# Between two batches of an attention and expert kernel: earlier statistics, an earlier square, and a page pass in two parts

## The edit

It has three parts. The statistics of group 5 (`whole_group_stats`) are computed at the end of batch 0, ahead of the last `x1_factors` (the last reciprocal), instead of ahead of tile 16's `sums`. On ACT, `squares` of tile 16 stands ahead of `root` of group 5. The first page pass is written anew: where the pass did two rows of 8 columns one after the other, it now does 16 columns in one instruction, without the additions of a count that is zero there, and it is cut in two: `first_page_chunks` (11 counts of `s_pg`) where the page pass was, behind `normal_qk` of tile 16, and `first_page_rows` (7 counts, up to 18) behind `low_qk` of tile 16, which is after `sums`, statistics and `normal_qk` of tile 17.

```diff
--- before.py
+++ after.py
@@ -153,6 +153,7 @@
         gs, prank, pge, prow = (scratch(i * MT * NE, (MT, NE)) for i in range(4))
         pz, pdn, pon, pdd, pup = (scratch(4 * MT * NE + i * NE, (NE,)) for i in range(5))
         prowf = scratch(4 * MT * NE + 5 * NE, (MT,))
+        pz2, pq2, po2 = (scratch(4 * MT * NE + 5 * NE + MT + i * 2 * NE, (2, NE)) for i in range(3))
         LATE = NSL - 2 * EARLY
         MARKS = (len(PASSES) + 1) * NE
         v32 = v_mm[:, :, :].rearrange("p a c -> p (a c)").bitcast(f32)
@@ -168,9 +169,10 @@
         ones16, before16 = (sb(n, [P, P], f16) for n in ("ones16", "before16"))
         tid = sb("tid", [P, NB * NT], u32)
         absent = e_x[:, :, :].rearrange("p s n -> p (s n)")[:, 0:2 * RW].bitcast(u32)
-        zero8 = sb("zero8", [P, NE], f32)
+        zero8 = sb("zero8", [P, 2 * NE], f32)
         chunk_id = sb("chunk_id", [1, NSL], f32)
-        cnt, chk, old, full = (sb(n, [P, 2, NE], f32) for n in ("cnt", "chk", "old", "full"))
+        cnt, old, full = (sb(n, [P, 2, NE], f32) for n in ("cnt", "old", "full"))
+        chk = sb("chk", [P, 3, NE], f32)
         inc = sb("inc", [P, len(PASSES) + 2, NE], f32)
         rowat = sb("rowat", [P, NB * NT], u32)
         eoff = sb("eoff", [1, NSL], u32)
@@ -670,9 +672,9 @@
                     g = b * NG + gi
                     for t in range(TG):
                         n, at = g * TG + t, gi * TG + t
+                        squares(n, at, t)
                         if first and t == 0 and b:
                             root(g + 1)
-                        squares(n, at, t)
                         if not (first and t < 1):
                             high_qk(n - 1, t - 1)
                         norms(n)
@@ -1040,8 +1042,6 @@
                     g = b * NG + gi
                     for t in range(TG):
                         n, at = g * TG + t, gi * TG + t
-                        if first and t == 0 and b:
-                            whole_group_stats(g + 1, gi + 1)
                         sums(n, at, t)
                         if first and t == 0 and b:
                             normal_factors(g + 1)
@@ -1053,14 +1053,14 @@
                             group_aggregates(g + 2)
                         if n >= 2:
                             normal_qk(n, t)
-                        if first and t == 0:
-                            for p, (pb, ga, gb) in enumerate(PASSES):
-                                if pb == b - 1 and gb == NG:
-                                    page(p)
+                        if first and t == 0 and b:
+                            first_page_chunks()
                         if n == 1:
                             gate_of_output()
                         if not (first and t < 1):
                             low_qk(n - 1, at - 1, t - 1)
+                        if first and t == 1 and b:
+                            first_page_rows()
                         if t == 2 and not last:
                             low_y(g + 1)
                         if t == 2 and gi + 2 < NG:
@@ -1263,22 +1263,13 @@
                     nt = (gb - ga) * TG
                     n = p * PAGE
                     r_, g_, w_ = prank[:, 0:nt, :], pge[:, 0:nt, :], prow[:, 0:nt, :]
-                    c0, c1, k0, k1, o0, o1, f0, f1 = (a[:, (p + i) % 2, :] for a in (cnt, chk, old, full) for i in (0, 1))
+                    c0, c1, o0, o1, f0, f1 = (a[:, (p + i) % 2, :] for a in (cnt, old, full) for i in (0, 1))
+                    k0, k1 = (chk[:, 1 + (p + i) % 2, :] for i in (0, 1))
                     i0, i1 = inc[:, p + 1, :], inc[:, p + 2, :]
                     dve.wait_ge(s_R, p + 1)
                     dve.tensor_tensor(c1, c0, ps_R[:, nt, :], ALU.add).then_inc(s_pg, 1)
                     dve.tensor_tensor(r_, ps_R[:, 0:nt, :], spread(c0, 1, nt), ALU.add).then_inc(s_pg, 1)
                     dve.wait_ge(s_pg, n + 1)
-                    if p == 0:
-                        dve.tensor_scalar(pz[:, :], c1, 1.0 / P, (P - 1.0) / (2 * P), ALU.mult, ALU.subtract).then_inc(s_ful, 1)
-                        dve.wait_ge(s_ful, 1)
-                        dve.tensor_scalar(k0, pz[:, :], MAGIC, MAGIC, ALU.add, ALU.subtract).then_inc(s_ful, 1)
-                        dve.wait_ge(s_ful, 2)
-                        dve.tensor_scalar(f0, k0, float(P), None, ALU.mult).then_inc(s_ful, 1)
-                        dve.tensor_tensor_scan(i0, k0, zero8[:, :], inc[:, 0, NE - 1:NE], ALU.add, ALU.add).then_inc(s_ful, 1)
-                        dve.wait_ge(s_ful, 4)
-                        dve.tensor_tensor(o0, i0, k0, ALU.subtract).then_inc(s_ful, 1)
-                        dve.wait_ge(s_ful, 5)
                     dve.tensor_scalar(pz[:, :], c1, 1.0 / P, (P - 1.0) / (2 * P), ALU.mult, ALU.add).then_inc(s_pg, 1)
                     dve.wait_ge(s_pg, n + 2)
                     dve.tensor_tensor(g_, r_, spread(f0, 1, nt), ALU.is_ge).then_inc(s_pg, 1)
@@ -1288,7 +1279,7 @@
                     dve.tensor_tensor(pdn[:, :], k1, k0, ALU.subtract).then_inc(s_pg, 1)
                     dve.tensor_scalar(f1, k1, float(P), None, ALU.mult).then_inc(s_pg, 1)
                     dve.wait_ge(s_pg, n + 6)
-                    dve.tensor_tensor_scan(i1, pdn[:, :], zero8[:, :], i0[:, NE - 1:NE], ALU.add, ALU.add).then_inc(s_pg, 1)
+                    dve.tensor_tensor_scan(i1, pdn[:, :], zero8[:, 0:NE], i0[:, NE - 1:NE], ALU.add, ALU.add).then_inc(s_pg, 1)
                     dve.wait_ge(s_pg, n + 8)
                     dve.tensor_tensor(pon[:, :], i1, k1, ALU.subtract).then_inc(s_pg, 1)
                     dve.wait_ge(s_pg, n + 9)
@@ -1307,6 +1298,55 @@
                     dve.wait_ge(s_pg, n + 16)
                     dve.tensor_reduce(prowf[:, 0:nt], w_, AX.X, ALU.add).then_inc(s_pg, 1)
                     dve.wait_ge(s_pg, n + 17)
+                    dve.tensor_copy(rowat[:, b * NT + ga * TG:b * NT + gb * TG], prowf[:, 0:nt]).then_inc(s_pg, 1)
+
+                def first_page_chunks():
+                    nt = (PASSES[0][2] - PASSES[0][1]) * TG
+                    c1, o1, f0, f1 = cnt[:, 1, :], old[:, 1, :], full[:, 0, :], full[:, 1, :]
+                    k2, before, i2 = chk[:, 1:3, :], chk[:, 0:2, :], inc[:, 1:3, :]
+
+                    def flat(a):
+                        return a.rearrange("p a e -> p (a e)")
+
+                    dve.wait_ge(s_R, 1)
+                    dve.tensor_scalar(pz2[:, 0, :], ps_R[:, nt, :], 1.0 / P, (P - 1.0) / (2 * P), ALU.mult, ALU.subtract).then_inc(s_ful, 1)
+                    dve.tensor_scalar(pz2[:, 1, :], ps_R[:, nt, :], 1.0 / P, (P - 1.0) / (2 * P), ALU.mult, ALU.add).then_inc(s_ful, 1)
+                    dve.tensor_copy(c1, ps_R[:, nt, :]).then_inc(s_pg, 1)
+                    dve.tensor_copy(prank[:, 0:nt, :], ps_R[:, 0:nt, :]).then_inc(s_pg, 1)
+                    dve.wait_ge(s_ful, 2)
+                    dve.tensor_scalar(k2, pz2, MAGIC, MAGIC, ALU.add, ALU.subtract).then_inc(s_pg, 1)
+                    dve.wait_ge(s_pg, 3)
+                    dve.tensor_tensor(pq2, k2, before, ALU.subtract).then_inc(s_pg, 1)
+                    dve.tensor_scalar(f0, k2[:, 0, :], float(P), None, ALU.mult).then_inc(s_pg, 1)
+                    dve.wait_ge(s_pg, 4)
+                    dve.tensor_tensor_scan(flat(i2), flat(pq2), zero8[:, :], inc[:, 0, NE - 1:NE], ALU.add, ALU.add).then_inc(s_pg, 1)
+                    dve.wait_ge(s_pg, 6)
+                    dve.tensor_tensor(po2, i2, k2, ALU.subtract).then_inc(s_pg, 1)
+                    dve.tensor_scalar(f1, k2[:, 1, :], float(P), None, ALU.mult).then_inc(s_pg, 1)
+                    dve.wait_ge(s_pg, 7)
+                    dve.tensor_tensor(pdd[:, :], po2[:, 1, :], po2[:, 0, :], ALU.subtract).then_inc(s_pg, 1)
+                    dve.wait_ge(s_pg, 9)
+                    dve.scalar_tensor_tensor(out=pup[:, :], in0=pq2[:, 1, :], scalar=0.0, in1=pdd[:, :], op0=ALU.is_gt, op1=ALU.mult).then_inc(s_pg, 1)
+                    dve.wait_ge(s_pg, 10)
+                    dve.tensor_tensor(o1, po2[:, 0, :], pup[:, :], ALU.add).then_inc(s_pg, 1)
+
+                def first_page_rows():
+                    b, ga, gb = PASSES[0]
+                    nt = (gb - ga) * TG
+                    r_, g_, w_ = prank[:, 0:nt, :], pge[:, 0:nt, :], prow[:, 0:nt, :]
+                    dve.wait_ge(s_pg, 5)
+                    dve.tensor_tensor(g_, r_, spread(full[:, 0, :], 1, nt), ALU.is_ge).then_inc(s_pg, 1)
+                    dve.wait_ge(s_pg, 12)
+                    dve.tensor_tensor(g_, g_, spread(pdd[:, :], 1, nt), ALU.mult).then_inc(s_pg, 1)
+                    dve.wait_ge(s_pg, 13)
+                    dve.tensor_tensor(g_, g_, spread(po2[:, 0, :], 1, nt), ALU.add).then_inc(s_pg, 1)
+                    dve.wait_ge(s_pg, 14)
+                    dve.scalar_tensor_tensor(out=w_, in0=g_, scalar=float(P), in1=r_, op0=ALU.mult, op1=ALU.add).then_inc(s_pg, 1)
+                    dve.wait_ge(s_pg, 15)
```

(5 more changed lines are left out.)

## The computation

```python
q = proj(w_q)
k = proj(w_k)
v = proj(w_v)
qn = _rmsnorm(q, q_gamma) * dh ** (-0.5)
kn = _rmsnorm(k, k_gamma)
sim = jnp.einsum('bhid,bhjd->bhij', qn, kn)
attn = jax.nn.softmax(sim, axis=-1)
out = jnp.einsum('bhij,bhjd->bhid', attn, v)
...
scores = jnp.einsum('bsh,eh->bse', x, gate_w)
chosen = jnp.argmax(scores, axis=-1)
onehot = jax.nn.one_hot(chosen, gate_w.shape[0], dtype=x.dtype)
expert_out = jnp.einsum('bsh,efh->bsef', x, expert_w)
return x + jnp.einsum('bsef,bse->bsf', expert_out, onehot)
```

## Baseline

| what | value |
|---|---|
| time, median of 3 runs | 668.17 us (667.89 to 668.72) |
| the profiled execution, its own time | 670.54 us |
| the profiled execution, its span | 668.7 us |
| PE, DVE, ACT, POOL busy | 600.7, 556.6, 540.5, 290.6 us |
| first page pass on DVE (L1269 to L1310) | from 311.42 to 316.57 us |
| the loads of x_all, issue to landing | 4.0 us at the median |

### Profiler output for the unedited kernel

One profiled execution on the slowest core, in us unless ns is written; L12 is line 12 of the kernel. 1 busy time (PEld: TensorE's weight loads), 2 busy tenths in 40 slices (PEclk: granted clock), 3 DMA queues, 4 the chain that ended last, 5 costly groups with the idle time before them and its releaser, 6 DMA issues. The chain is left out here.

```text
span 668.7 us, 21497 instructions
## 1 busy us (share of the span) xinstructions
PE 600.7 (90%) x8705; PEld 421.8 (63%) x8717; DVE 556.6 (83%) x1028; ACT 540.5 (81%) x892; POOL 290.6 (43%) x450
## 2 busy tenths in 40 slices
PE   4889789999999999978789799999999999677990
PEld 2677546666666666855677356666666668555880
DVE  5998888998898899877888689898888788896791
ACT  4698898898988889875788988888888888774781
POOL 3344434333333334066667432332333231477675
PEclk9999999999999999999899899999999999979996
DMA  5951189989889989212023588898989896125721
GB/s 166 302 140 31 37 165 174 172 153 186 166 162 171 174 163 169 86 42 85 33 73 95 112 157 162 157 169 150 169 153 167 149 170 154 40 73 169 264 83 50
DMA packets 60088, 91.82 MB, mean 137 GB/s; under 512 B 6993, under 2 KB 29780, under 8 KB 59990
## 3 DMA queue, kind: packets, MB, share of 16 engines
q0 software_dynamic: 34512, 65.08, 50.7%
q1 hardware_dynamic: 24902, 25.37, 13.0%
q10 hardware_dynamic: 576, 0.00, 0.0%
HBM read 15.87 MB, written 14.66 MB: 46 GB/s over the span
## 5 line engine op out<-in xcount | busy, mean ns | idle before, releaser
L719 ACT ACTIVATE e_f<-banks,nbias,c_ 128x1024 f32<-128x1024 f32 x172 | 200.4, 1202 | 40.2 <-PE banks L1591 28.8
L1591 PE MATMUL banks<-qk_T 128*128 128x512 f16 (+1 forms) x1024 | 215.6, 382 | 7.4 <-ACT qk_T L657 3.6
L1635 PE MATMUL banks<-v_mm,e_l 128*128 128x65 f16 x2048 | 201.7, 193 | 0.0
L1635 PEld LDWEIGHTS banks<-v_mm,e_l 128*128 128x128 f16 x2048 | 185.9, 97 | 0.0
L1151 DVE TENSOR_TENSOR e_l<-e_f,e_h 128x1024 f16<-128x1024 f32 x100 | 120.6, 1228 | 21.6 <-DMA e_h<-e_f 15.6
L1633 PE MATMUL banks<-v_mm,e_h 128*128 128x65 f16 x1184 | 117.9, 194 | 1.5 <-DVE e_l L1151 0.9
L1634 PE MATMUL banks<-v_lo,e_h 128*128 128x64 f16 x1184 | 117.9, 192 | 0.0
L1633 PEld LDWEIGHTS banks<-v_mm,e_h 128*128 128x128 f16 x1184 | 108.0, 97 | 13.8 <-issue 2.4
L1634 PEld LDWEIGHTS banks<-v_lo,e_h 128*128 128x128 f16 x1184 | 107.5, 98 | 9.9
L1591 PEld LDWEIGHTS banks<-qk_T 128*128 128x128 f16 (+1 forms) x1024 | 51.2, 96 | 96.9 <-issue 61.5
L719 ACT ACTIVATE x_all<-banks,nbias,c_ 128x1024 f32<-128x1024 f32 x84 | 98.5, 1201 | 2.6 <-DVE e_l L1151 2.0
(11 more groups left out here) (295 smaller groups left out, 1265.5 us busy)
## 6 DMA issues: line engine op xcount, KB each, us to landing
e_h<-e_f POOLq DMA_DIRECT2D x84, 256.0 KB, 3.8
e_x<-e_f POOLq DMA_DIRECT2D x62, 256.0 KB, 3.7
e_h<-x_all POOLq DMA_DIRECT2D x42, 256.0 KB, 4.2
e_x<-x_all POOLq DMA_DIRECT2D x28, 256.0 KB, 4.3
x_all<-x SPq DMA_DIRECT2D x12, 512.0 KB, 4.0
rows_d<-e_x SPq DMA_DIRECT2D x1, 5180.0 KB, 23.6
qk_T<-rows_d SPq DMA_DIRECT2D x20, 259.0 KB, 5.9
qk_T<-qk_T SPq DMA_DIRECT2D x16, 256.0 KB, 3.6
```

The lines of the kernel that those rows point to most:

```text
L719: act.activation(whole[s % ALL % NEF], ps_S[s % ALL % 3], ACT.Exp, bias=bias_of(h, k // NT), scale=CESC).then_inc(s_E, 1)
L1591: return pe.matmul(ps_S[s % ALL % 3][:, c * BANK:(c + 1) * BANK], k_T[rows, 1 - c if cross else c, h * N + j * P:h * N + (j + 1) * P], q_T ...
L1635: ins = pe.matmul(o, low[s % ALL % NLO][:, at], v[:, 0:DH + 1], start=False, stop=j == NT - 1, skip_group_check=True)
```

## A guess before measuring

Between the batches DVE's list was to set the pace, with POOL and ACT hanging on it. Tile 20's projection 1.2 us later plus about 1 us of low clock, some 1.4 us reaching the end, gave 669.6 us, range 667.2 to 671.2.

## On the chip

About level: a run takes 0.35% more time than it did.

The changed kernel took 670.73 us at the median of 13 runs (669.09 to 672.59), against 668.17 us before (665.95 to 669.62, 13 runs). The ratio is 1.0035, 95% interval 1.0022 to 1.0047: some 2.3 us slower (0.0035 x 668.17), by the interval 1.5 to 3.1 us.

A forecast was written before the change was run, and what follows sets the result against it.

The forecast's parts named there:

- a hold-up on POOL: POOL, in order, between the batches: rowat ready near 319.7 us instead of 316.6, then first scatter (1.11 us), then tile 17's gammas (1.10).
- Early statistics gain little, because the next load isn't there: DVE, front: tile 16's sums 1.9 us earlier, but group 6's load lands near 309.6 us, so gain some 0.35 us.
- The size of the two parts of the page pass: DVE: first part estimated at 2.3 us, second at 2.1 us; the old pass took 5.1 us.
- Tile 17's work comes earlier and tile 19 is projected at full clock: DVE and PE: tile 17's sums and normal_qk some 2.8 us earlier; PE projects tile 19 at full clock near 318 us.
- The late rowat holds the gammas of tile 17 back: POOL and ACT: rowat near 319.7 us instead of 316.6; ACT's high_qk of tile 17 moves from 320.65 to about 322.3.
- The start of tile 20's projection: PE: low_y done near 326.2 us, projection of tile 20 about 1.2 us later than before.
- The low clock moves to tile 20: PE: idle some 4 us ahead of tile 20, so the low clock moves there rather than vanishing, costing about 1 us more.
- of which 1.4 should last: End of the kernel: DVE's busy time leaves little slack, so some 1.4 us of the delay should reach the end.
- The way to the other side: Tile 17's gammas hardly later, 2.8 us and clock kept in good part: 666.2 us; faster by over 0.2% had chance 0.16.

## Review

### Why the prediction was right

The forecast was slower, 669.6 us, for a hold-up on POOL; measured were 670.73 us, ratio 1.0035 (1.0022 to 1.0047). **The main cause is the split of the page pass.** With its two parts together again and all else of the change kept, the kernel took 666.98 us against 669.08 before (ratio 0.9978); with the split alone it took 671.86 against 669.08 (1.0038). And the split costs through POOL: the kernel with the parts together, given one more wait that holds POOL's first scatter about as long as the split does, took 671.64 us against 668.69 (1.0038), though its page pass was not put off. In the change POOL stands idle for 7.12 us until rowat is there, with the gammas of tile 17 behind that wait: their input was ready at 316.1 us, and they ran at 320.52. The forecast was 1.1 us too low, inside its range.

- **Early statistics gain little, because the next load isn't there: right.** I expected 0.35 us. DVE waits 1.72 us for group 6's load and starts its statistics 0.5 us earlier. The early statistics and square alone took 668.2 us against 669.08 (0.9989, interval up to 1.0001).
- **The size of the two parts of the page pass: right.** I estimated 2.3 and 2.1 us; they took 2.6 us (310.64 to 313.25) and 2.1 us (316.96 to 319.07), against 5.1 us for the old one.
- **Tile 17's work comes earlier and tile 19 is projected at full clock: right.** I expected 2.8 us; tile 17's sums came 3.0 us earlier, counted from the last scaling reciprocal of batch 0. Tile 19's projection took 2.7 us instead of 4.0. It started at 318.83 and not near 318, as PE was busy until 318.57 with tile 18 at the low clock and the 12 matmuls without use behind it.
- **The late rowat holds the gammas of tile 17 back: right, too large.** I expected ACT's high_qk of that tile near 322.3 us; it came at 321.31 (320.65 before, with 0.3 us of offset between the traces, so 1.0 us later). rowat was ready at 319.07 and not at 319.7, and the gammas took 0.75 us and not the 1.10 of the trace before. So low_y of group 5 was done at 325.06 and not at 326.2.
- **The start of tile 20's projection: mis-sized.** I forecast it 1.2 us later; it came 0.33 us later. low_y, which it waits for, came 1.0 us later (its end, counted from the reciprocal, 25.94 us against 24.98), but in the kernel before PE was still busy then, until 325.08, with tile 19 at the low clock and with tile 17's transposes, and in the change it was not. Against the kernel with the page pass in one piece the same start is 2.0 us later (+0.33 against -1.71 us): that is what POOL's wait takes of the possible gain.
- **The low clock moves to tile 20: right, and mis-sized the other way.** I gave it 1 us, behind an idle time of some 4 us. PE idled 2.74 us ahead of tile 17's transposes, and tile 20's projection then took 4.3 us instead of 2.7, 1.6 us more. With the idle time filled by matmuls without use it took 2.8 us although it started as late, and the projections of batch 1 ended 0.08 us ahead of the kernel before, where the change ends them 1.41 us behind (669.87 us against 668.83, ratio 1.0015). The two wrong sizes make up for each other: 1.2 and 1 were forecast, of which 1.4 should last; 0.33 and 1.6 were measured, of which 1.41 lasted. The total came out near for that reason too, and that part of it is luck.
- **The way to the other side (2.8 us kept, as the gammas come hardly later)** is close to what happens when the gammas don't wait behind the first scatter. With all scatters moved behind the next tile's gammas the projections of batch 1 ended 2.14 us ahead of the kernel before. That kernel was slow all the same (671.42 us against 669.08): in its trace 2.9 us went at the start of attention, where its last two scatters stood ahead of the first cast. That leaves 0.8 us of loss, and the rest of the 2.3 us measured isn't explained. Its other form, the page pass in one piece, kept the gain to the end (666.98 us).
- **Not foreseen:** tile 18, projected earlier, ran at a granted clock of 0.56. It wasn't on the way that ended last: PE finished tile 19 at 321.57 us even so, and ACT came to that tile's squares only at 323.94, held up by the gammas of tile 17.

On the clock, "TensorE: Matmul & The Clock Gate" of the Trainium skill (Part 1, What's actually happening) says that activity releases a throttle which is the default, between 1.2 and 2.4 GHz, and that the number of slow matmuls at a kernel's start varies from run to run. The traces agree with the two levels: in stretches with a granted clock of 0.56 to 0.57, which lie mostly at the lower one, a pair of 512-column matmuls starts 0.85 to 0.86 us behind the last, and 0.46 to 0.47 us at full clock. In the middle of a kernel it varies too: two kernels with the same lists up to tile 20 had the low clock at different tiles.

What stays open: the times put the change at 2.3 us (1.5 to 3.1), the projections of batch 1 in the traces at 1.41. The lower end reaches to within 0.1 us of it. But by the first reciprocal of a head, at 407 us, the changed kernel's trace has gained 0.5 us back and stands 0.9 us behind, so some 1.4 us of the 2.3 are seen in no stage of the two traces. One profiled execution of each kernel, the one before a long one, can't say where the low clock falls in the others.

### What to carry to other kernels

When work on one engine is put off to let something else through, look at who waits for its result, and at what stands behind that wait in the waiting engine's list: a wait for something that nobody needs soon holds all that is behind it. Here the scatter was in no hurry, but the gammas of the next tile stood behind it. And price the idle time that a late wait makes on PE twice: once for itself, and once for the low clock that may follow.

### What the runs showed of the hardware that I had not expected

- Closing one gap of PE did not rid this stage of the low clock: in each of the nine traces it falls on tile 18, 19 or 20. It was granted at tile 19 in the kernel before (PE idle for 2.32 us ahead of it), at tiles 18 and 20 in the change (idle for 2.19 and 2.74 us), and at tile 18 alone with the page pass in one piece (2.07 us). A gap of 2.66 us ahead of tile 18 was followed by full clock in the kernel before.
- Two kernels with the same instructions on all engines up to tile 20 (all scatters, or the first five, one tile later) had it at tile 18 in one (PE busy 2.94 us of 3.5 at a granted clock of 0.74) and at tile 20 in the other (3.78 us of 4 at 0.57), and the sums of tile 21 were 1.5 us apart.
- The same gammas on POOL, 256 columns, took 1.10 us in some places and 0.73 to 0.75 in others. In the change they took 0.75 us at 320.52, when DVE was idle, 0.73 at 310.80, beside short instructions of DVE (8 to 128 columns), and 1.11 at 327.24, beside DVE's low_qk. That DVE's work is the reason was not tried.
